# In the front batches VectorE takes the second half's subtraction in every slot

## The chip, the cores and the metric

The kernel runs on one core of a Trainium2 chip. The metric is the device time of one launch in microseconds. Before the change it was 1706.35 us, the median of three runs (1706.29 to 1714.68).

## What is computed

Two layers over 32 batches of 256 tokens with 128 features. The first is a graph attention and an FFN with quantised weights; the second, in which the change lies, is a softmax attention with 16 heads of 8 features, whose scores are damped with distance, beside a mixture of eight experts, two for each token:

```python
qkv = x @ Wqkv_w.T + Wqkv_b
q, k, v = ...                                   # 16 heads of 8 features
scores = jnp.einsum('bhsd,bhtd->bhst', q, k) / jnp.sqrt(D)
decay = jnp.exp(-jnp.abs(distance_decay[0]) * dist)
scores = scores * decay
attn = jax.nn.softmax(scores, axis=-1)
out = jnp.einsum('bhst,bhtd->bhsd', attn, v)
...
out = out + h @ Wdown[e].T * weights[:, e:e + 1]   # for each of 8 experts
```

## The kernel before, in words

The second layer handles one batch after another, and in each batch one head after another: a batch has 16 slots (`UNITS`), one for each head. Every engine has its own instruction stream, written out in this order, and the streams meet at semaphores. In slot s:

- TensorE (PE) computes the scores of head s, two halves of 128 queries by 256 keys, into one of two PSUM banks (L1527). It may do so when VectorE has done slot s - 2 (`scored_max`). Then it transposes the finished scores of head s - 2 (`LAG`) in four 128 x 128 pieces (`turn`, L1485), for which both halves must have been subtracted. Then come the slot's other operations (`SLOT_OPS`).
- VectorE (DVE) multiplies each half by the decay and takes the row maximum in the same instruction (L1767: the product goes to one of four `sc` tiles, and a second instruction reads the maximum out into `rmx`). It may do so when the scores are there and the transposes of slot s - 4 are done.
- ScalarE (ACT) does the slot's evacuations of PSUM, then the exp of the transposed scores of head s - 2 (L1591), then subtractions. A subtraction turns a half into "row maximum minus score"; exp is applied to it with scale -1.
- Who subtracts which half depends on the kind of batch. In the 7 **front batches** (`kind == FIRST`, n = 0 to 6) ACT takes the first half in every slot and the second half in the even slots (`subtract` at L1597), and DVE the second half in the odd ones (its own `subtract`, L1672, directly behind the slot's two reductions; it waits on `scored_max`, which its own reduction raises). In the 23 batches with expert tiles (`MOE`) GpSimd (POOL) subtracts both halves (L1822), in the last two (`LAST_ONES`) POOL the first and ACT the second.

The other operations of a batch, in slots (PE issues them; ACT or DVE takes the result out of the one bank `misc`, one slot later, and PE may fill that bank again only then): pv1 in 2 (the matmuls of the exponentials with the values, L1495, heads 8 to 15 of the batch before; ACT evacuates into `ot`, L1571), v in 3 (the next batch's values, DVE L1653), oT1 in 4 (DVE L1703, L1707), aT in 6 (ACT), pr in 8 (DVE L1714), nT in 9 (ACT, into `nT`, L1571), pv0 in 10 (heads 0 to 7, L1495), qk in 12 (DVE L1645), oT0 in 14. pv1 and pv0 wait for the exps of all their 8 heads. q and k of the batches ahead are split into bf16 parts: ACT's `split_a` in slot 14 (L1578), DVE's `rest_a` in 15 (L1692), ACT's `split_b` in slot 0 (L1582), DVE's `rest_b` in slot 1 (L1696); SyncE's queue then writes the parts to DRAM and stacks them for the next batch (L1339, L1347).

Where these things stand in the queues matters: an engine takes its instructions in order. In slot 0 ACT's order is exp, subtractions, `split_b`. In slot 10 it is the evacuation of nT, exp, subtractions.

POOL does no subtraction in the front batches. It scatters the rows of all tokens to the experts' regions in DRAM, 128 indirect DMAs (L1841) and eight for padding (L1860), and SyncE loads the first expert rows (L1326) when all of them have landed. Expert tiles begin in batch 7: two transposes ahead of it (L1548), whose results DVE copies (`first_tiles`, L1730) behind all of its work of batch 6; the first expert matmuls (L1463) wait for these copies.

Of the kernel before, what the change touches and what calls it, by code (L numbers as in the profile page):

```python
# [40 lines left out]
def build(nc, h, h_t, w_lr_t, att, wf_t, ln_gamma, ln_beta, w_gate_up, w_down, w_qkv_t, qk_bias, v_bias,  # L41
# [14 lines left out]
    with ctx:  # L56
# [1133 lines left out]
        def unused(n, op):  # L1190

            return isinstance(n, int) and n + AHEAD.get(op, 0) >= NB

        def use(n, op):


            if isinstance(n, int) and n == 0:
                return len(OPENING) + [o for o in MISC_OPS if o not in BEFORE].index(op)
            first = len(OPENING) - len(BEFORE) + n * NM
            if not isinstance(n, int) or n < NB - 2:  # L1200
                return first + MISC_OPS.index(op)
            first -= sum(unused(m, o) for m in range(NB - 2, n) for o in MISC_OPS)
            return first + (list(BEFORE) if n == NB else [o for o in MISC_OPS if not unused(n, o)]).index(op)
# [84 lines left out]
        FIRST, MOE, LAST_ONES = range(3)  # L1288
# [43 lines left out]
        with nc.Block() as block:  # L1332
# [233 lines left out]
            def _(act):  # L1566
                def evacuate(op, m):

                    dst = {"nT": nT, "aT": atT, "pv": ot}[op[:2]]
                    act.wait_ge(misc_full, m + 1)  # L1570
                    act.activation(dst[:, :], misc[:, 0:2 * S if op[:2] == "pv" else S], ACT.Copy).then_inc(misc_free, 1)  # L1571
# [12 lines left out]
                def tanh(n, i, j):  # L1584
                    act.wait_ge(gu_full, tile(n, i) + 1)
                    act.activation(hh[i % 2][:, :], g_bank(i, j)[:, :], ACT.Tanh, scale=0.5).then_inc(tanh_done, 1)  # L1586

                def exp(n, s):
                    u = (s - LAG) % UNITS
                    act.wait_ge(turned, n * UNITS + s - LAG + 1 + EARLY)  # L1590
                    act.activation(pt[PT[u]][:, :], T_BANK[u % 2][:, :], ACT.Exp, scale=-1.0).then_inc(exped, 1)  # L1591
# [8 lines left out]
                def body(n, j, kind):  # L1600
                    tiles = kind == MOE
                    first = isinstance(n, int) and n == 0
                    for s in range(UNITS):
                        for op in SLOT_OPS.get((s - 1) % UNITS, []):
                            m = n if s else n - 1
                            if op[:2] in ("nT", "aT", "pv") and not (first and op in BEFORE) and not unused(m, op):
                                evacuate(op, use(m, op))
                        for op, i in (TILE_OPS.get((s - 1) % UNITS, []) if tiles else []):
                            if op == "gu":
                                tanh(n, i, j)  # L1610
                        if s >= LAG or not first:
                            exp(n, s)
                        if kind == FIRST:
                            subtract(n, s, 0)
                        if kind == FIRST and s % 2 == 0 or kind == LAST_ONES:
                            subtract(n, s, 1)
                        if s == 0 and not unused(n, "v"):
                            split_b(n + 1)
                        if s == 14 and not unused(n, "qk"):
                            split_a(n + 2)  # L1620
# [19 lines left out]
            def _(dve):  # L1640
# [101 lines left out]
                def body(n, j, kind):  # L1742
                    tiles = kind == MOE
                    first = isinstance(n, int) and n == 0
                    for s in range(UNITS):
                        for op in SLOT_OPS.get((s - 1) % UNITS, []):
                            m = n if s else n - 1
                            if first and (s == 0 or op in BEFORE):
                                continue
                            if unused(m, op):  # L1750
                                continue
                            if op == "qk":
                                qk_out(m + 2, use(m, op))
                            elif op == "v":
                                v_out(1 - j, use(m, op))
                            elif op[:2] in ("oT", "pr"):
                                out_op(m, op)
                        if tiles and (s or not (isinstance(n, int) and n == FREE)):
                            for op, i in TILE_OPS.get((s - 1) % UNITS, []):
                                if op == "yx":  # L1760
                                    yx_copy(n if s else n - 1, i, j if s else 1 - j)
                        dve.wait_ge(scores, n * UNITS + s + 2)
                        dve.wait_ge(turned, n * UNITS + s - 3 + EARLY)
                        dve.sem_inc(dve_passed, 1)
                        for i in range(QT):
                            q = (s % 4) * QT + i
                            ins = dve.tensor_tensor_reduce(sc[s % 4][:, i * S:(i + 1) * S], S_BANK[s % 2][:, i * S:(i + 1) * S],  # L1767
                                                           decay[:, i * S:(i + 1) * S], 1.0, -3.0e38,
                                                           ALU.mult, ALU.max, rmx[:, q:q + 1])
                            ins.then_inc((max_first, scored_max)[i], 1)  # L1770
                        if kind == FIRST and s % 2:
                            subtract(n, s)
                        if tiles:
                            for op, i in TILE_OPS.get(s - 1, []):
                                if op == "gu":
                                    hidden(n, i, j)
                        if kind == LAST_ONES:
                            for k, m in ADD_AT.get((n - NB + LAST) * UNITS + s, []):
                                add_slot_rows(k, m)
                        if s == 1 and not unused(n, "v"):  # L1780
                            rest_b(n + 1)
                        if s == 4 and not unused(n, "nT"):
                            norm_next(n + 2)
                        if s == 15 and not unused(n, "qk"):
                            rest_a(n + 2)
                        if s == 13:
                            v = x[:, bass.ds(n * S, S)].rearrange("p (k d) -> p k d", d=D)
                            dve.tensor_tensor(v, v, ob[:, :].unsqueeze(1).broadcast_to((P, 2, D)), ALU.add).then_inc(ob_added, 1)
# [145 lines left out]
```

## Time and profile before

| | |
|---|---|
| median of three runs | 1706.35 us (1706.29 to 1714.68) |
| the profiled execution | 1712.89 us, its span 1711.1 us |
| mean granted clock of TensorE | 0.892 |
| PE busy | 1403.1 us (82%) |
| DVE busy | 1237.0 us (72%) |
| POOL busy | 888.9 us (52%) |
| ACT busy | 720.6 us (42%) |
| reductions on DVE, L1767 | 1024, 388.4 us |
| subtractions on ACT, L1597 | 200, 95.2 us, 505 ns each |
| subtractions on POOL, L1822 | 768, 385.2 us, 512 ns each |
| chain that ended last | PE 41%, DVE 12%, issue 7%, ACT 2% |

The span is the time from the first instruction to the last. Busy time of an engine is the time in which one of its instructions ran; instructions overlap at their edges, so the distance from one start to the next is often shorter than a duration. The granted clock is the share of full speed that TensorE was given. "Idle before, releaser" is the time for which an engine stood still ahead of an instruction, and what ended it. The front batches lie between 604 and 779 us of the span.

### The profile page before, as it was taken

The numbers are of one execution on the slowest core, as the hardware profiler recorded it, in microseconds if no ns is written. First come the engines' busy times: TensorE is split into PE (matmuls) and PEld (weight loads), VectorE is DVE, ScalarE is ACT, GpSimd is POOL, SyncE is SP. The second block draws the span as 40 slices with busy tenths as digits, with TensorE's granted clock in tenths as the row PEclk, the third lists the DMA queues.
The fourth block names the chain that finished last, engine by engine and source line by source line (L and its number), as shares of the span: only waits on it lengthen the run. The fifth ranks groups of instructions, "written<-read, shape, count | busy, mean of one in ns | idle before, by whom it ended". The sixth has DMA issues, their size and how long they took to land.

```text
span 1711.1 us, 40996 instructions
## 1 busy us (share of the span) xinstructions
PE 1403.1 (82%) x10969; PEld 1137.6 (66%) x10970; DVE 1237.0 (72%) x4038; ACT 720.6 (42%) x1408; POOL 888.9 (52%) x1235
## 2 busy tenths in 40 slices
PE   8893565666656178889999999999999999999976
PEld 5681344444456055558888888888888888888854
DVE  5547999999956667776777676777667677766767
ACT  2211333334223178884444444444444444444445
POOL 0001666666620476753565565566556556555645
PEclk9667888778855589989999999999999999999998
DMA  6000000000030254556555666556556656656676
GB/s 217 1 0 0 1 0 0 0 0 0 1 84 0 47 107 95 96 94 147 135 146 134 128 138 144 135 135 144 133 128 139 140 137 137 143 133 129 135 176 209
DMA packets 145859, 165.44 MB, mean 97 GB/s; under 512 B 16304, under 2 KB 95984, under 8 KB 145680
## 3 DMA queue, kind: packets, MB, share of 16 engines
q1 hardware_dynamic: 137040, 146.72, 38.0%
q0 software_dynamic: 8768, 18.11, 4.0%
q8 instruction: 23, 0.38, 0.1%
q14 instruction: 28, 0.23, 0.1%
HBM read 128.83 MB, written 35.94 MB: 96 GB/s over the span
## 4 chain that ended last, share of the span: by engine, by line
PE 41%; DVE 12%; issue 7%; ACT 2%; DMA 2%; DVEq 1%; POOL 1%; SPq 1%; POOLq 0%; ACTq 0%
PE bank L1463 13%; PE bank L1485 8%; PE bank L1495 7%; DVE sc L1767 5%; PE bank L1470 5%; PE bank L1527 4%; PE bank L1446 1%; PE bank L1442 1%; DVE yx L1724 1%; ACT pt L1591 1%; DVE hh L1685 1%; DVE at L1707 1%; POOL sc L1822 1%; ACT sc L1597 1%; DVE rmx L1767 1%
## 5 line engine op out<-in xcount | busy, mean ns | idle before, releaser
L1767 DVE CUSTOM_DVE_ANT_0 sc<-bank,decay 128x256 f32<-128x256 f32 x1024 | 388.4, 420 | 304.0 <-PE bank L1527 302.7
L1822 POOL TENSOR_SCALAR sc<-sc,rmx 128x256 f32<-128x256 f32 x768 | 385.2, 512 | 379.2 <-DVE rmx L1767 375.6
L1591 ACT ACTIVATE pt<-bank 128x512 f32<-128x512 f32 x512 | 304.7, 595 | 197.3 <-PE bank L1485 181.1
L1485 PE MATMUL bank<-ident,sc 128*128 128x128 f32 x2048 | 329.5, 280 | 20.9 <-POOL sc L1822 16.5
L1463 PE MATMUL bank<-yx,wst 128*128 128x128 f32 x2208 | 277.0, 279 | 31.5 <-DVE yx L1724 28.7
L1463 PEld LDWEIGHTS bank<-yx,wst 128*128 128x128 f32 x2208 | 257.1, 192 | 58.7 <-DVE yx L1723 43.6
L1485 PEld LDWEIGHTS bank<-ident,sc 128*128 128x128 f32 x2048 | 237.9, 142 | 62.9 <-issue 20.4
L1527 PE MATMUL bank<-kst,qst 96*128 96x256 bf16 x1024 | 200.5, 277 | 32.4 <-DMA kst<-qk_parts 17.0
L1586 ACT ACTIVATE hh<-bank 128x512 f32<-128x512 f32 x138 | 82.5, 598 | 246.4 <-PE bank L1463 246.4
L867 PE MATMUL bank<-wgu,f_xqT 128*128 128x352 f32 x256 | 114.5, 606 | 85.9 <-DVE f_hq L686 85.4
L1837 POOL DMA_INDIRECT moe_slot_rows<-yx,xr x138 | 149.3, 1082 | 28.1 <-issue 24.6
L1841 POOL DMA_INDIRECT moe_x_rows<-y,slot x128 | 124.8, 975 | 41.8 <-issue 41.5
L1470 PE MATMUL bank<-wdm,hh 128*128 x1104 | 145.8, 275 | 0.0
L867 PEld LDWEIGHTS bank<-wgu,f_xqT 128*128 128x128 f32 x256 | 61.4, 252 | 122.9 <-issue 110.1
L1527 PEld LDWEIGHTS bank<-kst,qst 96*128 96x128 bf16 x1024 | 95.0, 100 | 67.2 <-DVE rmx L1767 26.6
L1495 PE MATMUL bank<-pt,va 128*32 128x256 f32 x2048 | 130.7, 398 | 7.7 <-ACT nT L1571 5.0
L1470 PEld LDWEIGHTS bank<-wdm,hh 128*128 128x128 f32 x1104 | 134.1, 192 | 0.0
L1597 ACT ACTIVATE sc<-sc,rmx 128x256 f32<-128x256 f32 x200 | 95.2, 505 | 43.0 <-DVE rmx L1767 41.7
L814 ACT ACTIVATE f_sg<-bank 128x704 f32<-128x704 f32 x32 | 24.3, 758 | 192.7 <-PE bank L867 192.7
L1495 PEld LDWEIGHTS bank<-pt,va 128*32 128x32 f32 x2048 | 62.5, 114 | 57.1 <-issue 16.4
L1687 DVE SCALAR_TENSOR_TENSOR hh<-hh,bank 128x512 f32<-128x512 f32 x138 | 94.8, 687 | 4.8
L639 POOL TENSOR_TENSOR f_x<-f_x 128x512 f32<-128x512 f32 x16 | 27.2, 1701 | 132.5 <-DVE f_x L634 132.5
(273 smaller groups left out, 2201.9 us busy)
## 6 DMA issues: line engine op xcount, KB each, us to landing
wst<-in_w_gate_t_dram SPq DMA_DIRECT2D x141, 256.0 KB, 2.9
wst<-in_w_up_t_dram SPq DMA_DIRECT2D x141, 256.0 KB, 3.8
qk_parts<-qkp SPq DMA_DIRECT2D x32, 384.0 KB, 2.4
qst<-qk_parts SPq DMA_DIRECT2D x192, 64.0 KB
kst<-qk_parts SPq DMA_DIRECT2D x192, 64.0 KB
xr<-moe_x_rows SPq DMA_DIRECT2D x144, 65.0 KB, 2.8
xT<-in_h_t_dram SPq DMA_DIRECT2D x8, 512.0 KB, 8.5
y<-moe_slot_rows SPq DMA_DIRECT2D x8, 512.0 KB, 16.2
```

What stands on the lines that cost most here:

```text
L867: mm = pe.matmul(bank[2 * g + k][:, 0:FI], xqT[j][:, k * P:(k + 1) * P], wgu[:, g * FI:(g + 1) * FI], start=True, stop=True)
L1463: mm = pe.matmul(b[:, c * P:(c + 1) * P], wst[i % NW][:, o:o + P], yx[(i - 2) % NY][:, D:2 * D], start=True, stop=True)
L1470: mm = pe.matmul(G_BANK[:, 0:D], hh[i % 2][:, c * P:(c + 1) * P], wdm[:, bass.ds(col + c * D, D)], start=(c == 0), stop=(c == HC - 1))
L1485: mm = pe.transpose(T_BANK[u % 2][:, c * S + i * P:c * S + (i + 1) * P], sc[u % 4][:, i * S + c * P:i * S + (c + 1) * P], ident[:, :])
L1495: mm = pe.matmul(misc[i * VW:(i + 1) * VW, a * S:(a + 1) * S], va[j][:, (c * H1 + u) * VW:(c * H1 + u + 1) * VW], pt[PT[u]][:, c * S:(c + ...
L1527: mm = pe.matmul(S_BANK[s % 2][:, i * S:(i + 1) * S], qst[j][:, s * S + i * P:s * S + (i + 1) * P], kst[j][:, s * S:(s + 1) * S], start=Tr ...
L1591: act.activation(pt[PT[u]][:, :], T_BANK[u % 2][:, :], ACT.Exp, scale=-1.0).then_inc(exped, 1)
L1597: act.activation(sc[s % 4][:, i * S:(i + 1) * S], sc[s % 4][:, i * S:(i + 1) * S], ACT.Identity, scale=-1.0, bias=rmx[:, q:q + 1]).then_in ...
L1767: ins = dve.tensor_tensor_reduce(sc[s % 4][:, i * S:(i + 1) * S], S_BANK[s % 2][:, i * S:(i + 1) * S], decay[:, i * S:(i + 1) * S], 1.0, - ...
L1822: pool.tensor_scalar(sc[s % 4][:, i * S:(i + 1) * S], sc[s % 4][:, i * S:(i + 1) * S], -1.0, rmx[:, q:q + 1], ALU.mult, ALU.add).then_inc( ...
L1837: pool.indirect_dma_start(slot_rows[:, :], bass.IndirectOffsetOnAxis(ap=xr[j][i][:, D:D + 1].bitcast(U32), axis=0), yx[i % NY][:, 0:D], No ...
L1841: pool.indirect_dma_start(x_rows[:, :], bass.IndirectOffsetOnAxis(ap=slot[:, t:t + 1], axis=0), y[:, t * RW:(t + 1) * RW], None).then_inc( ...
```

## The change

Two conditions: ACT no longer takes the second half in the front batches, and DVE takes it in every slot of them. The subtractions of the second half in the slots 0, 2, 4, ... 14 of 7 batches, 56 in all, go from ACT to DVE. Each stands on DVE directly behind the reductions of its slot. The semaphores are the same, and what is computed is too.

```diff
@@ -1612,7 +1612,7 @@
                             exp(n, s)
                         if kind == FIRST:
                             subtract(n, s, 0)
-                        if kind == FIRST and s % 2 == 0 or kind == LAST_ONES:
+                        if kind == LAST_ONES:
                             subtract(n, s, 1)
                         if s == 0 and not unused(n, "v"):
                             split_b(n + 1)
@@ -1768,7 +1768,7 @@
                                                            decay[:, i * S:(i + 1) * S], 1.0, -3.0e38,
                                                            ALU.mult, ALU.max, rmx[:, q:q + 1])
                             ins.then_inc((max_first, scored_max)[i], 1)
-                        if kind == FIRST and s % 2:
+                        if kind == FIRST:
                             subtract(n, s)
                         if tiles:
                             for op, i in TILE_OPS.get(s - 1, []):
```

DVE's stream before, in batch 1: the reductions of slot 6 (tile sc2, each an ISA row with a read-out of the maximum behind it) and the beginning of slot 7 (sc3):

```order
L1767 ISA sc2,rmx<-bank,decay 128x256
L1767 ISA rmx 128x1
L1767 ISA sc2,rmx<-bank,decay 128x256
L1767 ISA rmx 128x1
L1762 REGISTER_ALU
L1767 ISA sc3,rmx<-bank,decay 128x256
```

The same place with the change:

```order
L1767 ISA sc2,rmx<-bank,decay 128x256
L1767 ISA rmx 128x1
L1767 ISA sc2,rmx<-bank,decay 128x256
L1767 ISA rmx 128x1
L1669 REGISTER_ALU
L1672 TENSOR_SCALAR sc2<-sc2,rmx 128x256
L1767 ISA sc3,rmx<-bank,decay 128x256
```

A subtraction now stands between the reductions of an even slot and those of the next. It is so in each even slot of the front; the odd ones had it already.

ACT's stream before, in slot 0 of a front batch: the exp of head 14 (pt8), both subtractions of slot 0 (sc0), `split_b` (qkp), and the exp of head 15 (pt9), for which pv1 waits:

```order
L1591 ACTIVATE pt8<-bank 128x512
L1595 REGISTER_ALU
L1597 ACTIVATE sc0<-sc0,rmx 128x256
L1595 REGISTER_ALU
L1597 ACTIVATE sc0<-sc0,rmx 128x256
L1581 REGISTER_ALU
L1582 ACTIVATE qkp<-qk 128x512
L1590 REGISTER_ALU
L1591 ACTIVATE pt9<-bank 128x512
```

With the change:

```order
L1591 ACTIVATE pt8<-bank 128x512
L1595 REGISTER_ALU
L1597 ACTIVATE sc0<-sc0,rmx 128x256
L1581 REGISTER_ALU
L1582 ACTIVATE qkp<-qk 128x512
L1590 REGISTER_ALU
L1591 ACTIVATE pt9<-bank 128x512
```

The second subtraction ahead of `split_b` is gone. PE's, POOL's and SyncE's streams are unchanged.

## Rows read from the trace of the kernel before

**Rows 1.** Windows: stretch, length, busy time (instructions) by engine, granted PE clock, DMA, GB/s
```profile
core 0: us, PE busy (x) PEld busy (x) DVE busy (x) ACT busy (x) POOL busy (x), PEclk, DMA share, GB/s
604.00:779.00 175.00, 151.48 (x1248) 102.31 (x1248) 130.21 (x603) 146.26 (x320) 112.42 (x124) 0.92 0.53 103
779.00:1711.00 932.00, 871.82 (x8075) 757.66 (x8074) 652.27 (x2515) 404.04 (x717) 534.44 (x906) 0.99 0.61 141
...
651.00:654.00 3.00, 1.72 (x11) 0.94 (x10) 2.85 (x12) 2.74 (x7) 2.44 (x2) 1.00 0.13 44
...
726.00:733.00 7.00, 6.54 (x44) 3.15 (x44) 4.12 (x18) 4.86 (x11) 3.19 (x4) 0.51 0.24 85
```

**Rows 2.** Waits from 604 to 779 us: waiting <- waited for: us, times, longest
```profile
DVE sc L1767 <- PE bank L1527: 49.6, 19, 14.8
...
ACT sc L1597 <- DVE rmx L1767: 24.9, 22, 16.0
```

**Rows 3.** Timeline of DVE: start, duration, instruction, idle time before; behind pv0, behind pv1
```profile
719.32 0.42 DVE L1767 CUSTOM_DVE_ANT_0 sc<-bank,decay 128x256 f32<-128x256 f32 x1 [2.43 <-PE bank L1527]
...
656.52 0.42 DVE L1767 CUSTOM_DVE_ANT_0 sc<-bank,decay 128x256 f32<-128x256 f32 x1 [1.60 <-PE bank L1527]
```

**Rows 4.** Timeline of PE: pv1 and pv0 of three batches, transposes ahead of a pv1
```profile
654.05 1.93 PE L1495 MATMUL bank<-pt,va 128*32 128x256 f32 x32 [0.56 <-ACT pt L1591]
...
665.77 1.93 PE L1495 MATMUL bank<-pt,va 128*32 128x256 f32 x32 [0.72 <-ACT nT L1571]
...
704.61 2.42 PE L1495 MATMUL bank<-pt,va 128*32 128x256 f32 x32
...
716.84 1.93 PE L1495 MATMUL bank<-pt,va 128*32 128x256 f32 x32 [0.72 <-ACT nT L1571]
...
728.35 1.06 PE L1485 MATMUL bank<-ident,sc 128*128 128x128 f32 x4
729.54 1.93 PE L1495 MATMUL bank<-pt,va 128*32 128x256 f32 x16
...
743.17 1.93 PE L1495 MATMUL bank<-pt,va 128*32 128x256 f32 x32 [0.72 <-ACT nT L1571]
```

**Rows 5.** Timelines of DVE (slots 7 to 9) and of ACT (slots 9, 10)
```profile
712.51 0.42 DVE L1767 CUSTOM_DVE_ANT_0 sc<-bank,decay 128x256 f32<-128x256 f32 x1
...
712.86 0.42 DVE L1767 CUSTOM_DVE_ANT_0 sc<-bank,decay 128x256 f32<-128x256 f32 x1
...
713.44 0.35 DVE L1672 TENSOR_SCALAR sc<-sc,rmx 128x256 f32<-128x256 f32 x1
713.71 0.42 DVE L1767 CUSTOM_DVE_ANT_0 sc<-bank,decay 128x256 f32<-128x256 f32 x1
...
714.72 0.42 DVE L1767 CUSTOM_DVE_ANT_0 sc<-bank,decay 128x256 f32<-128x256 f32 x1
...
716.00 0.51 ACT L1597 ACTIVATE sc<-sc,rmx 128x256 f32<-128x256 f32 x1
716.39 0.39 ACT L1571 ACTIVATE nT<-bank 128x256 f32<-128x256 f32 x1
```

**Rows 6.** Timelines of DVE and ACT ahead of pv1 at 729.54
```profile
727.11 0.42 DVE L1767 CUSTOM_DVE_ANT_0 sc<-bank,decay 128x256 f32<-128x256 f32 x1
...
727.58 0.91 ACT L1597 ACTIVATE sc<-sc,rmx 128x256 f32<-128x256 f32 x2 [0.30 <-DVE rmx L1767]
728.40 0.61 ACT L1582 ACTIVATE qkp<-qk 128x512 bf16<-128x512 f32 x1
728.92 0.57 ACT L1591 ACTIVATE pt<-bank 128x512 f32<-128x512 f32 x1
```

**Rows 7.** DVE's subtractions: shortest, median, longest ns, first and last start
```profile
L1672 DVE TENSOR_SCALAR sc<-sc,rmx x56: 352/354/562, 605.6 to 777.2; 128x256 f32<-128x256 f32 x56
```

**Rows 8.** Timeline of PE: the first expert matmuls
```profile
778.40 2.05 PE L1463 MATMUL bank<-yx,wst 128*128 128x128 f32 x16 [1.23 <-DVE yx L1730]
```

**Rows 9.** POOL's scatters (ns as in rows 7), and SyncE's first load behind them
```profile
L1841 POOL DMA_INDIRECT moe_x_rows<-y,slot x128: 954/958/1477, 575.8 to 747.3; - x128
...
765.27 0.38 SPq L1326 DMA_DIRECT2D xr<-moe_x_rows  x1
```

## The prediction

> **What bounds the kernel now.** I read the windows view first. The front batches take the stretch from 604 to 779 us, 175 us for 7 batches of 16 slots: 25 us a batch. PE is busy 151 us of it, ACT 146, DVE 130, so no engine is full, and shares of busy time decide nothing. Behind it PE is busy 872 of 932 us, and nothing that the change moves runs there [rows 1]. The waits of the front stretch show engines waiting in turn: DVE for PE's scores (49.6 us), ACT for DVE's maxima (24.9 us) [rows 2].
>
> What this order of waits does shows when one batch is followed in time. All engines meet at two points of a batch: the value matmuls pv1 (in slot 2, for the batch before) and pv0 (in slot 10). PE does nothing else in them, so DVE runs out of scores and waits, 2.43 us behind pv0, 1.60 us behind a pv1 at full clock [rows 3]. Each starts a stretch anew. A is the stretch from pv1 to pv0 (704.61 to 716.84, 12.23 us), B that from pv0 to pv1 (716.84 to 729.54, 12.70 us) [rows 4].
>
> **What ends A.** The reader is to see that pv0 starts 0.45 us behind the start of ACT's evacuation of nT (716.39), and its idle time is put down to that [rows 4, 5]. That operation stands in ACT's queue directly behind the subtraction of slot 9, started at 716.00. Could ACT have taken it earlier? A first half can be taken 0.47 us behind the start of its reduction (727.11, 727.58) [rows 6]; that of slot 9 starts at 714.72 [rows 5], so it was ready at 715.19. ACT's queue bounds A, but narrowly: DVE has a slack of **0.81 us**.
>
> **What ends B.** pv1 waits for ACT's exp at 728.92, that for split_b at 728.40, that for the two subtractions of the next batch's slot 0 at 727.58; before these ACT idles, for DVE's reduction that started at 727.11 [rows 6]. B is DVE's, **with no slack**.
>
> **The price of one subtraction on DVE.** With nothing between them, reductions follow each other after 0.35 us (712.51, 712.86). With a subtraction between them it is 0.85 (712.86, 713.71), since it waits for the maximum that DVE itself has just read out: it starts 0.58 us behind that reduction, and the next one 0.27 behind it [rows 5]. So one costs 0.85 - 0.35 = **0.50 us**; 56 of them are 28 us of DVE's time. Bounds: the longest of today's 56 took 562 ns against a median of 354 [rows 7], which makes 0.71 us; if the wait cost nothing, 0.27 would be left. I take 0.50, which has the median duration in it. The Trainium skill, VectorE: DVE Perf Modes, section The DRAIN you can't avoid, says of a chain of Vector copies that a semaphore after each costs nothing extra. By that rule a subtraction would cost 0.27 us and the sum be 1.3 us. The rows speak against it here: the wait is for the result of the instruction just ahead.
>
> **The sum.** Eight subtractions a batch move (slots 0, 2, ... 14); ACT gives back 0.41 us for each (two in 0.82, 727.58 to 728.40) [rows 6].
> - A: those of slots 4, 6 and 8 stand ahead of the reduction of slot 9, 3 x 0.50 = 1.50 us. DVE uses up its slack and becomes the bound; ACT, 1.2 us lighter, waits for it. A grows by 1.50 - 0.81 = **0.69 us**.
> - B: those of slots 12 and 14 stand ahead of the reduction of slot 0, 1.00 us. Between that reduction and split_b ACT has one subtraction less, 0.41 us. B grows by **0.59 us**.
> - Those of slots 10, 0 and 2 I cost at nothing, as they fall into DVE's waits behind pv0 and pv1. Behind pv0 DVE comes 4 x 0.50 = 2.00 us later and pv0 0.69 later, so 1.1 of 2.43 us of waiting stay. Behind pv1 it is 2.00 against 0.59: of 1.60 us 0.19 stay [rows 3]. That cover is thin; were it gone, each would cost up to 0.50.
> - PE needs slot 0's second half for the transposes ahead of pv1, and this is now DVE's too. The second reduction starts 0.35 behind 727.11 + 1.00, the subtraction 0.58 later and takes 0.35: over at 729.39. Two of four transposes follow, half of 1.06 us at the lower clock [rows 4]: 729.9, ahead of 730.13, where ACT lets pv1 start.
> - SyncE's copies of the q and k parts wait for DVE's rest_b, which comes 1.5 us later. They are for the next batch, a whole A and most of B away: nothing. POOL and its queue have no part in it.
> - 1.28 us a batch, times 7, is 9.0 us. Batch 0 is counted like the others, though it has no pv1 ahead. The last B ends otherwise: PE waits at 778.40 for DVE's copy of the first expert tile, behind all of DVE's work and none of ACT's [rows 8], so it grows by the whole 1.00: +0.4.
> - Clock: A takes 12.23 us with a short fall of TensorE's clock at its pv1, 13.63 with a long one (729.54 to 743.17, granted 0.51 from 726 to 733, the lower level of 1.2 GHz), 11.72 with none (654.05 to 665.77, granted 1.00, 2.4 GHz) [rows 1, 4]. It fell while PE waited for DVE at the end of B. Five of six B stretches of the front end with a fall; PE will wait somewhat longer in each, so I give the sixth a short one too: +0.5.
>
> Together **9.9 us**. The profiled execution took 1712.89 us (its span 1711.1), 6.5 above the median of the runs shown. The sum is a difference within its rows, and I put it on the median: 1706.35 + 9.9 = **1716.3 us**, 0.6% slower.
>
> **The rivals.**
> 1. *The clock falls long in every batch* (0.16). The rest as forecast, but the three A with a short fall and the one with none take the long form: 3 x 1.40 + 1.91 = 6.1 us in place of 0.5, 1721.9 us. For it: DVE holds PE up more at just this place. Against: DVE does so today, and only two of six are long.
> 2. *Part is absorbed* (0.18). First halves and exps come earlier from a lighter ACT, PE turns earlier, and DVE finds small gaps to close: half the price, +5, 1711.4 us. Against: DVE idles nowhere between slot 4 and pv0 in that batch but for its own results.
> 3. *The wait costs nothing* (0.04), the rule quoted above, 0.27 us each: A grows by 0.81 - 0.81 = 0, B by 0.54 - 0.41 = 0.13, times 7 is 0.9, and the last B has 0.4 more: 1.3, 1707.7 us.
> 4. *Faster* (0.05). ACT's queue ends A, so with a slack of DVE over 1.50 us A would gain what ACT gives back, 3 x 0.41 = 1.23 us, against B's 0.59: 7 x (0.59 - 1.23) = -4.5, 1701.9 us. With as much room in B, B would gain 0.41 too: 7 x -1.64 = -11.5, 1694.9 us. It decides at a slack of 1.50 us in A and 1.00 in B; the rows show 0.81 and none.
> 5. *GpSimd is held up* (0.05). POOL's scatters run beside these subtractions; after the last listed at 747.3 come eight more, to about 758, and SyncE loads the first expert rows at 765.27, behind all of them [rows 9]. If each of the some 49 subtractions added until then held a scatter by the worst excess there (1477 against 958 ns), they would end 25 us later, and with them the first expert tile comes up to 25 us late: 1731 us. The Trainium skill, SBUF — State Buffer, section Who interferes with whom, has such a rule: a Vector operation in a two-port mode, tensor_scalar among them, and GpSimd block each other on the shared port, which starves descriptor generation. Against: beside the 56 subtractions of today the scatters have a median of 958 and a minimum of 954 ns [rows 9].
>
> **How the numbers follow.** 0.52 is left for the forecast, with its own span of 6 to 14 us over the median; the price bounds of 0.27 and 0.71 us give 1.3 and 17. A measurement of this kernel tells some 0.5%, 8.5 us, from no change. Slower by more: 0.42 of the forecast's 0.52, rivals 1 and 5, and 0.02 of rival 2, in all 0.65. Within it: 0.10, 0.16, rival 3 and 0.02 of rival 4, 0.32. Faster: 0.03, the rest of rival 4. The range 1709 to 1724.5 takes in rivals 1 and 2 and leaves out 3, 4, 5 and a little of the tails.
>
> **What would show it.** DVE's subtraction counted 112 times, ACT's 144. The stretch of the front batches some 10 us longer, all behind it as long as before. An A with a clock of 1.00 at 12.4 in place of 11.7 us, B at 13.3 in place of 12.7. ACT's wait for DVE's maxima up from 24.9 to 50 us or more; DVE's for scores down from 49.6 to about 32. The forecast is wrong if A does not grow (rivals 3, 4), if the scatters lengthen (5), if subtractions on DVE stand at another distance than 0.85 us, or if time is added behind the front.

## The result, and the profile after

| | before | after |
|---|---|---|
| median, us (runs) | 1707.31 (4) | 1735.34 (4) |
| lowest to highest | 1706.29 to 1714.68 | 1733.81 to 1748.85 |
| profiled execution (its span) | 1712.89 (1711.1) | 1736.25 (1734.5) |

The ratio is 1.018, with a 95% interval of 1.013 to 1.023: 1.8% slower, where 0.6% was forecast, and outside the range. The page after counts DVE's instructions, 56 more than before (x4038), and one number that the prediction did not use: the instruction packets of queue 14, which the page of before has as "q14 instruction: 28, 0.23, 0.1%".

```profile
PE 1402.0 (81%) x10969; PEld 1131.8 (65%) x10970; DVE 1257.6 (73%) x4094; ACT 704.1 (41%) x1352; POOL 883.9 (51%) x1235
...
q14 instruction: 79, 0.65, 0.1%
```

**Where the time went.** The same two stretches are cut in both traces: from PE's first scores to the first expert batch's pv1 (the front), and from there over 23 expert batches. Windows of before, then of after:

```profile
603.12:781.89 178.77, 155.13 (x1275) 105.25 (x1276) 131.48 (x609) 147.54 (x323) 114.43 (x128) 0.92 0.52 101
781.89:1606.12 824.23, 789.43 (x7349) 694.49 (x7349) 579.63 (x2246) 351.83 (x616) 480.65 (x836) 1.00 0.61 137
```
```profile
596.09:786.68 190.59, 154.75 (x1274) 102.66 (x1275) 150.80 (x665) 131.39 (x267) 116.19 (x128) 0.94 0.50 95
786.68:1628.81 842.13, 792.75 (x7349) 694.52 (x7349) 581.65 (x2246) 351.79 (x616) 474.29 (x836) 1.00 0.60 135
```

The front took 11.8 us more. The stretch behind it, in which each engine has the same count of instructions, took 17.9 us more; the tail 0.7. This execution came to the front 7.0 us earlier: 23.4 in all. (Where the front begins varies whatever the kernel: the first pv0 stands between 607.3 and 618.7 us in the profiled executions of this document.) So the larger part lies where I had forecast nothing. The waits of DVE there, from 958 to 1628 us, name a row that before has nowhere in its expert batches, and the timeline shows one of its nine:

```profile
DVE sc L1767 <- PE bank L1527: 181.4, 122, 3.1
DVE yx L1723 <- issue: 18.5, 9, 2.3
```
```profile
1050.27 0.69 DVE L1692 TENSOR_TENSOR qk<-qk,qkp 128x512 f32<-128x512 f32 x1
1052.95 0.29 DVE L1723 COPY yx<-bank 128x128 f32<-128x128 f32 x1 [2.00 <-issue]
```

The reader is to see "issue": DVE stands for 2.0 us and waits for no semaphore. L1723 is the first instruction behind the back jump of the expert loop, which holds two batches, so one in two batches has it: its B takes 19.5 to 19.9 us in place of 18.4, the other 18.75, and all A but one 19.08 as before.

**The front** behaves much as forecast. DVE's rows in slots 6 to 9 of a batch, in which A has the long form: a subtraction 0.57 us behind its reduction (712.64, 713.21), the next reduction 0.27 behind that.

```profile
712.64 0.42 DVE L1767 CUSTOM_DVE_ANT_0 sc<-bank,decay 128x256 f32<-128x256 f32 x1
...
713.21 0.35 DVE L1672 TENSOR_SCALAR sc<-sc,rmx 128x256 f32<-128x256 f32 x1
713.48 0.42 DVE L1767 CUSTOM_DVE_ANT_0 sc<-bank,decay 128x256 f32<-128x256 f32 x1
...
716.01 0.40 DVE L1714 TENSOR_TENSOR x<-x,bank 128x256 f32 x1
716.33 0.41 DVE L1767 CUSTOM_DVE_ANT_0 sc<-bank,decay 128x256 f32<-128x256 f32 x1
```

And the end of A, on PE and then on ACT (PE's list breaks off within pv0):

```profile
703.77 3.25 PE L1495 MATMUL bank<-pt,va 128*32 128x256 f32 x32
...
716.54 0.43 PE L1439 MATMUL bank<-ident,nin 128*128 128x128 f32 x2 [1.22 <-DVE x L1714]
717.62 0.64 PE L1495 MATMUL bank<-pt,va 128*32 128x256 f32 x8
```
```profile
716.79 0.51 ACT L1597 ACTIVATE sc<-sc,rmx 128x256 f32<-128x256 f32 x1 [0.60 <-DVE rmx L1767]
717.20 0.36 ACT L1571 ACTIVATE nT<-bank 128x256 f32<-128x256 f32 x1
```

Two things now come from DVE one behind the other. PE's transposes for nT wait for its addition in slot 8 (L1714, above) and are over at 716.97. ACT waits 0.60 us for its reduction of slot 9 (716.33), subtracts at 716.79, evacuates nT at 717.20, directly behind, and pv0 follows 0.42 us later. Where ACT waits for PE in this trace, it starts 0.04 to 0.08 us behind PE's end; here it starts 0.23 behind it. So the reduction of slot 9 ends A, and the transposes would have allowed it some 0.15 us sooner. The distances are the same in all six A of this trace. Before, ACT did not wait there, and the evacuation stood behind the subtraction in its queue [rows 5].

Waits of the front, from 597 to 786 us: ACT's for DVE's maxima doubled, DVE's for scores fell [rows 2].

```profile
ACT sc L1597 <- DVE rmx L1767: 48.0, 67, 16.0
...
DVE sc L1767 <- PE bank L1527: 33.5, 15, 14.8
...
PE bank L1439 <- DVE x L1714: 7.7, 6, 1.6
```

DVE's subtraction and POOL's scatter, for [rows 7, 9]:

```profile
L1672 DVE TENSOR_SCALAR sc<-sc,rmx x112: 352/353/548, 597.9 to 782.0; 128x256 f32<-128x256 f32 x112
```
```profile
L1841 POOL DMA_INDIRECT moe_x_rows<-y,slot x128: 954/958/1452, 568.8 to 744.3; - x128
```

### The profile page after: what moved, and what is told of

It is laid out like the page before. It is cut to its first block, busy times and chain, and to the rows that moved or that the text cites. A ratio compares the mean times of both kernels' runs of the same rounds, so it can differ in the third digit from the quotient of the medians.

```text
span 1734.5 us, 41052 instructions
## 1 busy us (share of the span) xinstructions
PE 1402.0 (81%) x10969; PEld 1131.8 (65%) x10970; DVE 1257.6 (73%) x4094; ACT 704.1 (41%) x1352; POOL 883.9 (51%) x1235
## 4 chain that ended last, share of the span: by engine, by line
PE 43%; DVE 13%; issue 7%; DMA 2%; DVEq 1%; POOL 1%; SPq 1%; ACT 0%; POOLq 0%; ACTq 0%
PE bank L1463 13%; PE bank L1485 8%; PE bank L1495 7%; DVE sc L1767 5%; PE bank L1470 5%; PE bank L1527 5%; PE bank L1446 1%; PE bank L1442 1%; DVE yx L1724 1%; DVE rmx L1767 1%; DVE hh L1685 1%; DVE at L1707 1%; PE bank L1516 1%; DMA kst<-qk_parts 1%; PE bank L1476 1%
## 5 line engine op out<-in xcount | busy, mean ns | idle before, releaser
L1485 PE MATMUL bank<-ident,sc 128*128 128x128 f32 x2048 | 326.4, 279 | 19.6 <-POOL sc L1822 18.1
L1837 POOL DMA_INDIRECT moe_slot_rows<-yx,xr x138 | 142.7, 1034 | 28.4 <-issue 24.0
L1841 POOL DMA_INDIRECT moe_x_rows<-y,slot x128 | 126.6, 989 | 45.8 <-issue 45.5
L1495 PE MATMUL bank<-pt,va 128*32 128x256 f32 x2048 | 135.4, 409 | 2.5 <-ACT pt L1591 1.5
L1597 ACT ACTIVATE sc<-sc,rmx 128x256 f32<-128x256 f32 x144 | 72.9, 506 | 64.3 <-DVE rmx L1767 63.5
```

The lines of the kernel that those rows point to most:

```text
L1485: mm = pe.transpose(T_BANK[u % 2][:, c * S + i * P:c * S + (i + 1) * P], sc[u % 4][:, i * S + c * P:i * S + (c + 1) * P], ident[:, :])
L1495: mm = pe.matmul(misc[i * VW:(i + 1) * VW, a * S:(a + 1) * S], va[j][:, (c * H1 + u) * VW:(c * H1 + u + 1) * VW], pt[PT[u]][:, c * S:(c + ...
L1837: pool.indirect_dma_start(slot_rows[:, :], bass.IndirectOffsetOnAxis(ap=xr[j][i][:, D:D + 1].bitcast(U32), axis=0), yx[i % NY][:, 0:D], No ...
L1841: pool.indirect_dma_start(x_rows[:, :], bass.IndirectOffsetOnAxis(ap=slot[:, t:t + 1], axis=0), y[:, t * RW:(t + 1) * RW], None).then_inc( ...
```

## The experiments

One table for all, worked out from the starts of pv0 and pv1 in each profiled execution: means of the first six B and six A, the last B, the 23 expert batches, and the packets of queue 14. "Loop at" is the place of the expert loop's first instruction in DVE's stream, counted in the built program; that loop has 328 instructions. The change adds 50 ahead of it: 24 subtractions (8 in the code of batch 0, 16 in the front loop), the increment that goes with each, and 2 more. The ratio is to the kernel before, timed beside each; where a kernel has one run, its time stands there (the kernel before: some 1707 us).

| kernel | loop at | B | A | last B | 23 expert batches | packets | ratio (95%) |
|---|---|---|---|---|---|---|---|
| before | 1146 | 12.58 | 12.65 | 13.87 | 863.06 | 28 | |
| the change | 1196 | 13.21 | 13.74 | 14.78 | 881.14 | 79 | 1.018 (1.013 to 1.023) |
| e1_before_pad50 | 1196 | 12.53 | 12.56 | 15.50 | 879.10 | 79 | 1.008 (1.005 to 1.011) |
| e2_before_pad150 | 1296 | 12.54 | 12.92 | 15.51 | 875.75 | 79 | 1.008 (1.004 to 1.011) |
| e3_change_pad100 | 1296 | 13.11 | 14.16 | 14.79 | 879.34 | 79 | 1.015 (1.011 to 1.019) |
| e4_before_pad25 | 1171 | 12.58 | 12.58 | 13.87 | 878.88 | 78 | one run, 1730.0 us |
| e5_before_pad256 | 1402 | 12.52 | 12.50 | 13.87 | 864.07 | 30 | 1.004 (1.002 to 1.006) |
| e6_change_pad206 | 1402 | 14.21 | 14.09 | 14.90 | 863.69 | 40 | 1.014 (1.010 to 1.018) |
| e10_change_placed | 1246 | 13.33 | 14.10 | 14.78 | 863.34 | 29 | 1.008 (1.005 to 1.010) |
| e11_before_pad128 | 1274 | 12.65 | 12.19 | 15.71 | 863.56 | 29 | one run, 1706.3 us |
| e12_slots468 | 1246 | 12.53 | 13.24 | 15.50 | 864.27 | 29 | one run, 1720.6 us |
| e13_slots12_14 | 1246 | 13.78 | 13.29 | 17.50 | 863.91 | 30 | one run, 1728.8 us |
| e14_slots0_2_10 | 1246 | 12.16 | 12.07 | 15.05 | 863.53 | 29 | 0.999 (0.997 to 1.002) |
| e15_before_later | 1146 | 12.16 | 11.47 | 16.32 | 863.16 | 28 | 0.998 (0.996 to 1.000) |
| e16_change_later | 1246 | 12.65 | 11.29 | 19.13 | 863.22 | 29 | 1.000 (0.998 to 1.003) |
| e17_later_0_2_10 | 1246 | 12.10 | 11.48 | 29.88 | 863.93 | 29 | 0.997 (0.995 to 1.000) |

**Where the time behind the front comes from.** The theory: the added code moves the expert loop in DVE's stream, and from its new place the loop's instructions are fetched anew in each pass. The rival: the front leaves something behind (a later scatter, a busier queue). The edit is N increments of a semaphore that nobody waits for, ahead of all batches:

```diff
+                for _ in range(50):
+                    dve.sem_inc(dve_passed, 1)
                 batches(dve, body, first_tiles, last_tile)
```

*e1_before_pad50*, the kernel before with N = 50:

> The kernel before, with 50 semaphore increments added to DVE's stream ahead of the first front batch, where DVE waits 14.8 us for scores. Nothing else changes, but DVE's expert loop then starts at instruction 1196 of its stream as in the changed kernel, in place of 1146. Theory 1 (place of the loop in DVE's stream): the front stays at its 165.3 us from the first pv0 to the first pv1 of the expert batches; the expert batches grow by 17 to 18 us in all, with a 2 us idle of DVE once in two batches at the loop's jump back; about 1.010 of the kernel before. Theory 2 (the front's new timing carries into the expert batches, through the phase of queues or DMAs): nothing grows, 1.000.

The front was that of before, and the expert batches 16.0 us longer, with the stall of the change. It needs no subtraction moved. DVE's waits from 958 to 1628 us:

```profile
DVE sc L1767 <- PE bank L1527: 181.2, 123, 3.1
DVE yx L1723 <- issue: 18.6, 9, 2.2
```

*e2_before_pad150* (the kernel before, N = 150) and *e3_change_pad100* (the change, N = 100) both put the loop at 1296:

> The kernel before, with 150 semaphore increments at the same place; the expert loop starts at 1296. Theory 1: if blocks of 256 instructions count, this place is harmless again, and the time is that of the kernel before, 0.997 to 1.003. Rival: the increments themselves, or any later place, cost; then it is at least as slow as with 50.

> The changed kernel with 100 increments at the same place, so that its expert loop too starts at 1296. Theory 1: the expert batches are back at 824 us for 22 of them (18.39 and 19.08 us for the halves), no 2 us idle, and what is left is the front's 11 to 12 us: 1.006 to 1.008 of the kernel before. Theory 2: still 1.017.

Both kept 79 packets and the long expert batches. That 150 further are as bad as 50 was against what I expected of them; the place matters, but not by the rule I had in mind.

*e4_before_pad25* (N = 25) and *e5_before_pad256* (N = 256):

> The kernel before with 25 increments, the expert loop at 1171. Theory 1 says that there is a threshold between 1146 and 1196 and nothing in between: either all of the 17 us or none. A cost that grows with the number of added instructions would give some 9 us.

> The kernel before with 256 increments ahead of the front, DVE's expert loop at instruction 1402 = 1146 + 256. Theory 1a (what counts is the place modulo a block of 256 instructions): the expert batches are as before, 18.39 and 19.08 us for the halves, some 28 instruction packets in place of 79, and the time is 0.998 to 1.002 of the kernel before. Theory 1b (anything that moves the loop from its place, or makes the stream longer, costs): 1.007 to 1.010 as with 25, 50 and 150.

25 instructions cost as much as 50, 15.8 us: a threshold, not a price for each. 256 gave the expert batches back, at 864.07 us and 30 packets, so the total length of the code is not the cause. e5's ratio of 1.004 fits another source, the increments themselves. They follow each other after 0.093 us, 24 us in all, ahead of DVE's first reductions, where DVE has 14.8 us of waiting to cover them. PE waits there for 10 us, where it is 0.63 in the kernel before and 0.64 with up to 150 increments.

```profile
605.61 0.61 PE L1527 MATMUL bank<-kst,qst 96*128 96x256 bf16 x2 [10.01 <-DVE rmx L1767]
```

*e6_change_pad206*, the change with N = 206, loop at 1402 as in e5:

> The changed kernel with 206 increments, its expert loop at 1402 too. Theory 1a: the 17 us of the expert batches go and only the front's growth stays, 11 to 12 us, 1.006 to 1.008 of the kernel before. Theory 1b: 1.014 to 1.018.

The expert batches came back, but the front's loop (at 955 then) stalled at its own back jump, here in the timeline of DVE, and two B took 15.9 and 16.4 us. So the stall belongs to any loop at a bad place. The front's was at a good one in the change, at 749.

```profile
681.74 0.42 DVE L1767 CUSTOM_DVE_ANT_0 sc<-bank,decay 128x256 f32<-128x256 f32 x1 [2.43 <-issue]
...
739.94 0.42 DVE L1767 CUSTOM_DVE_ANT_0 sc<-bank,decay 128x256 f32<-128x256 f32 x1 [2.60 <-issue]
```

*e10_change_placed* is the change with 50 increments between the two loops, in DVE's code of the first expert batch. *e11_before_pad128* is the kernel before with N = 128.

```diff
+                        for _ in range({2: 5, 3: 5, 4: 5, 5: 5, 6: 5, 7: 5, 8: 5, 9: 5, 10: 5, 11: 5}.get(s, 0) if tiles and isinstance(n, int) else 0):
+                            dve.sem_inc(dve_passed, 1)
```

> The change, with 50 increments of a semaphore that nobody waits for spread over VectorE's code of the first expert batch (5 a slot, slots 2 to 11), behind the front loop and ahead of the expert loop. The front loop stays where the change has it (instruction 749 of VectorE's stream), the expert loop starts at 1246 in place of 1196. Theory (where the loop's code starts decides whether VectorE's instructions are fetched again in each pass): 23 expert batches in 863 to 865 us as before, not 881; no idle time 'issue' of 2 us ahead of L1723; some 30 instruction packets in place of 79; the front as with the change, 176 to 178 us from the first pv0 to the first expert pv1; so 11 to 13 us above the kernel before, ratio 1.006 to 1.008. Rival (the expert batches are longer because of what the front leaves behind, or because of the code's total length, which is now longer still): they stay at 879 to 881 us and the ratio at 1.016 to 1.018.

> The kernel before with 128 increments ahead of the front, so that the expert loop starts at instruction 1274 in place of 1146. Theory with blocks of 128 instructions: the loop touches as many blocks as before, so 23 expert batches in 863 to 865 us, and 28 to 31 instruction packets. Theory with blocks of 256 instructions: it stands half a block off, and is as long as with 50 or 150 increments, 875 to 880 us, with some 79 packets.

Both came out by the theory. With the change's subtractions all in place and 50 useless instructions more, the expert batches took 863.34 us, and the median fell from 1735.34 to 1719.72 us. And 128 is as harmless as 256. The expert loop was good at 1146, 1246, 1274 and 1402, and bad at 1171, 1196 and 1296. These starts fit a rule in which the start within a period of 128 instructions counts (good at 122, 94, 122 and 122; bad at 19, 44 and 16). The packets of queue 14 are of 8,192 bytes, and one carries 128 instructions: 128 more of them add one packet to the 28 (e11), 256 more add two (e5).

The trace also has the time of each packet. From 958 to 1628 us, while the expert loop runs, the kernel before has none. The change has 45 there:

```profile
q14 instruction: 45, 0.37, 0.2%
```

They are five in each pass of the loop. In one pass they start at 1043.99, 1050.94, 1053.36, 1057.20 and 1089.13 us. DVE's back jump stands at 1049.96, the second packet ends at 1051.41, and DVE begins L1723 at 1052.95. So the code of the loop is loaded anew in every pass, and a load falls into the stall.

**The sizes in the front.** Three kernels give DVE part of the eight subtractions alone, with the expert loop at 1246; slots not named stay with ACT. With the two semaphores of before, ACT and DVE would raise the same one, and PE's wait could be met by either; such versions (e7_slots468_pad238, e8_slots12_14_pad242) have no time. In these three a third semaphore counts the slots for PE. The lines of e12_slots468:

```diff
-                        if kind == FIRST and s % 2 == 0 or kind == LAST_ONES:
+                        if kind == FIRST and s % 2 == 0 and s not in (4, 6, 8) or kind == LAST_ONES:
                             subtract(n, s, 1)
...
-                        if kind == FIRST and s % 2:
+                        if kind == FIRST and (s % 2 or s in (4, 6, 8)):
                             subtract(n, s)
```

> The kernel before, with the second-half subtractions of slots 4, 6 and 8 alone given to VectorE (81 increments in the first expert batch keep the expert loop at 1246, where it should run as before). The prediction's term for A: each of the six A stretches (pv1 to pv0) grows by 3 x 0.50 less VectorE's slack of 0.81 us, 0.69 us, and B not at all (12.6 us), so the front by 4 to 5 us. With the whole change A grew by 1.1 us: if three subtractions alone give 1.1 too, the slack was smaller or the price higher than I took (a slack of 0.4, or 0.64 each); if they give 0.7, the rest comes from how A begins once B is longer. Expert batches 863 to 865 us.

At a full clock A took 12.41 to 12.66 us, 0.8 more than the 11.72 of before; after a long fall 14.2 to 14.4 against 13.63, 0.7 more. PE's rows, from the end of one A to the end of the next, show its wait for DVE's addition ahead of pv0 in this kernel too:

```profile
747.19 0.43 PE L1443 MATMUL bank<-ident,nin 128*128 128x128 f32 x2 [1.19 <-DVE x L1718]
748.27 1.93 PE L1499 MATMUL bank<-pt,va 128*32 128x256 f32 x32
760.93 1.93 PE L1499 MATMUL bank<-pt,va 128*32 128x256 f32 x32 [0.56 <-ACT pt L1595]
772.26 0.43 PE L1443 MATMUL bank<-ident,nin 128*128 128x128 f32 x2 [1.15 <-DVE x L1718]
773.34 1.93 PE L1499 MATMUL bank<-pt,va 128*32 128x256 f32 x32
```

The same with (12, 14) is e13_slots12_14:

> The kernel before, with the second-half subtractions of slots 12 and 14 alone given to VectorE (85 increments in the first expert batch, expert loop at 1246). The prediction's term for B: 2 x 0.50 with no slack, and ScalarE keeps the second subtraction of slot 0 ahead of split_b, so B (pv0 to pv1) grows by the whole 1.00 us, from 12.6 to 13.6, and A stays at its 12.2 (short fall of the clock) and 13.6 (long fall) us, with perhaps more of the long ones. The front then grows by 7 us, up to 9 with the clock. Rival: if part is absorbed, B grows by 0.5. Expert batches 863 to 865 us.

B grew by 1.20 (forecast 1.00), and TensorE's clock fell at the end of each: the six pv1 took 2.97 to 3.64 us, where 1.93 is the time at full clock. Its last B has 17.50: PE waited 2.10 us for the first expert tile, and its sixteen expert matmuls ran 3.78 us where they took 2.05 [rows 8].

With (0, 2, 10) it is e14_slots0_2_10:

> The kernel before, with the second-half subtractions of slots 0, 2 and 10 alone given to VectorE (81 increments in the first expert batch, expert loop at 1246). These three the prediction costs at nothing, since they fall into VectorE's waits behind pv0 and pv1, and ScalarE has 0.41 us less between the reduction of slot 0 and split_b. If that is right and split_b ends B, B shrinks by 0.41 us (12.6 to 12.2) and A stays: 7 x 0.41 = 2.9 us less, some 1704 us where before has 1707, ratio 0.998. Rival (the cover is thin, and the wait of the value transposes for slot 0's second half now bounds B): B stays at 12.6 or grows by up to 0.5, ratio 1.000 to 1.002. Expert batches 863 to 865 us in both.

B fell by 0.42 us, and the four A at a full clock took 11.71, 11.74, 11.95 and 11.96, where before has 11.72: the three are free or nearly so, and split_b's relief is a gain. The ratio does not show it (0.999, the interval holds 1).

**Is it the wait or the number of operations?** *e15_before_later* postpones DVE's subtraction past the first reduction of the next slot, in the kernel before; *e16_change_later* does so in e10_change_placed, for all slots but the last.

```diff
                             ins.then_inc((max_first, scored_max)[i], 1)
-                        if kind == FIRST and s % 2:
+                            if kind == FIRST and i == 0 and s and ((s - 1) % 2):
+                                subtract(n, s - 1)
+                        if kind == FIRST and s == UNITS - 1:
                             subtract(n, s)
```

> The kernel before; VectorE's second-half subtraction of each odd slot is placed behind the first reduction of the next slot in place of directly behind its own maximum (slot 15's stays where it is); nothing changes engine, the counts of instructions are the same. Theory for the price (0.50 us for a subtraction, of which 0.23 is the wait for the maximum just read out, and 0.27 the work): each postponed one gives 0.23 us back; A, which ScalarE's queue ends, gains nothing directly; B, which VectorE's reductions end, has two of them (slots 11 and 13) ahead of the reduction of slot 0: 12.6 to 12.15, 7 x 0.46 = 3.2 us less, some 1704 us, ratio 0.998. If the 0.23 is no wait for the result but the engine's own gap, nothing moves: B 12.6, ratio 1.000. Rival: first halves come 0.27 us later in the slots behind, and ScalarE's exps with them, so A grows by some 0.3 us and the ratio is 1.000 to 1.001. Expert batches 863 to 865 us.

> The change, with VectorE's second-half subtraction of each slot but the last behind the first reduction of the next slot (slot 15's in place), and the 50 increments in the first expert batch (front loop at 749, expert loop at 1246, as in e10_change_placed). Theory (the front's 11 to 14 us are the price of 0.50 for each subtraction, half of it the wait for VectorE's own maximum, plus a clock that falls long because TensorE waits for VectorE): each of the 15 postponed subtractions costs 0.27 in place of 0.50. A: three more than before, 0.81, against the same 0.81 of slack and 0.28 that the odd ones give back (A of e15_before_later was 11.44 without a fall of the clock): 11.5 to 12.0. B: two more than the 12.14 of e15_before_later, 0.54, less 0.41 that ScalarE is spared ahead of split_b: 12.2 to 12.3. So the front shrinks from 179 us (e10_change_placed) to 163 to 168 and the ratio from 1.0075 to between 0.999 and 1.003. Rival (the front grew because VectorE's queue has 56 operations more, whatever they wait for): A and B give back only what 0.23 us a subtraction of the odd slots is worth, as in e15_before_later, some 9 us or less, with the long falls of the clock left: 170 us or more, ratio 1.004 or more.

In e15_before_later the subtraction starts 0.35 us behind that reduction, with its read-out (it was 0.58 where it waited for its own maximum [rows 5]), and the next reduction follows 0.27 us later:

```profile
699.15 0.43 DVE L1767 CUSTOM_DVE_ANT_0 sc<-bank,decay 128x256 f32<-128x256 f32 x1
699.50 0.08 DVE L1767 DVE_READ_ACCUMULATOR2_ANT rmx<- 128x1 f32 x1
699.50 0.35 DVE L1672 TENSOR_SCALAR sc<-sc,rmx 128x256 f32<-128x256 f32 x1
699.77 0.42 DVE L1767 CUSTOM_DVE_ANT_0 sc<-bank,decay 128x256 f32<-128x256 f32 x1
```

The 0.23 us were the wait. B came to 12.16 as expected. A was to gain nothing and gained 0.25 against the full-clock form; the clock fell in none of the six batches (granted 1.00 from 620 to 750 us, 0.93 from 629 to 768 in before):

```profile
620.00:750.00 130.00, 112.92 (x1016) 77.73 (x1016) 101.77 (x479) 116.44 (x256) 92.48 (x105) 1.00 0.53 101
```

e16 has the change's 112 subtractions on DVE, and against e10_change_placed its B fell from 13.33 to 12.65 and its A from 14.10 to 11.29, with one fall of the clock. Its six batches of front took 18.1 us less (132.55 against 150.64 from the first pv0 to the last front pv1). The rival, the number of operations, would have left 170 us for the whole front; it took 162.76, of which 19.13 are the last B. The ratio is 1.000. B is 0.35 us above the expected range, A 0.2 below.

*e17_later_0_2_10* joins e15 and e14:

> A version meant to be below both kernels: e15_before_later (VectorE's subtractions postponed behind the next slot's first reduction) with the second halves of slots 0, 2 and 10 given to VectorE as in e14_slots0_2_10 (expert loop at 1246). If the two gains add: B 12.14 less up to 0.41 in six batches, A 11.44, so up to 2.5 us less than e15_before_later in the front batches; but the last B, in which TensorE waited there for the rows of the first expert tile until 760.52, ends with that load and not with the front, so of the gain little may reach the end: ratio between 0.996 and 0.998. Rival (reductions of slots 0 to 3 and 10 and 11 now bound, or the first expert tile's load bounds the whole stretch): the ratio is that of e15_before_later, 0.998, or above it.

Its ratio to the kernel before is 0.997, its interval just below 1 (0.9945 to 0.9999); e15's is 0.998 (0.9960 to 1.0001). The two can't be told apart. The medians are 1705.1 and 1702.4 us beside 1707.0 and 1707.4 of before. A and B were those of e15. The profiled execution was the longest of its twelve, and shows what bounds the last B once the front is shorter. POOL's row, then PE's wait for the first expert rows:

```profile
742.55 0.97 POOL L1849 DMA_INDIRECT moe_x_rows<-y,slot  x1 [9.52 <-issue]
```
```profile
775.70 0.48 PE L1552 MATMUL bank<-ident,xr 128*128 128x128 f32 x1 [11.87 <-DMA xr<-moe_x_rows]
```

## Why the prediction was wrong

- **The step that failed** is "Behind it PE is busy 872 of 932 us, and nothing that the change moves runs there", and with it "all behind it as long as before". No operation was moved there, and 17.9 us were lost there all the same. e1 makes 16.0 us of that loss with no subtraction moved, and e10 removes it with all of them moved. The change's 50 instructions shift the expert loop by 50 places. Costing a change by its operations alone left out that its code has a length. None of the five rivals had it.
- **The mechanism of that loss.** Shown is: a threshold, harmless shifts of 128 and 256, packets of 128 instructions, five of them in each pass of a slow loop and none in a fast one, 2.0 us of idle DVE at each back jump with such a load in it. My reading is that a loop which touches three blocks of 128 runs from what is held, and one that touches four does not. The seven starts fit this if each block boundary lies 41 to 62 places off my count: then 328 instructions from 1146, 1246, 1274 and 1402 touch three, from 1171, 1196 and 1296 four. The front's own loop bears it out: with the change it has 322 instructions; from 749 it touches three and had no stall, from 955 (e6) four and had one. From 849 (e3) it had none, which narrows the offset to 47 to 62. Why three are held and four are not is open. The Trainium skill, Runtime: NRT & Kernel Launch, section Instruction fetch mechanics, has the rule: a taken branch whose target lies outside the window that is held forces a fetch before execution goes on. The trace agrees, with the stall and a packet behind the back jump. The section also states blocks of 256 instructions and a window of two of them; here a packet of queue 14 has 128 and the period is 128, so the measurement decides on the block.
- **The price of a subtraction**, 0.50 us, was right: 0.57 and 0.27 in the trace, and DVE's way from slot 3 to slot 9 grew by 1.65 us in the mean (forecast 1.50). e15 and e16 show that 0.23 of it is the wait. Rival 3 is out: the rule quoted with it from the Trainium skill (VectorE: DVE Perf Modes, section The DRAIN you can't avoid) is stated of a chain of copies and does not carry over to a wait on the result of the instruction just ahead.
- **B**, "grows by 0.59": it grew by 0.63, and its parts alone gave 1.20 (forecast 1.00) and -0.42 (forecast -0.41).
- **A**, "0.69": the path was the one named, DVE's reduction of slot 9, then ACT's subtraction, the evacuation of nT and pv0. Alone, in e12, A grew by 0.7 to 0.8 at equal clock. In the whole change the mean grew by 1.09. Its one A with a granted clock of 1.00 took 13.09 us, where I had named 12.4; 0.31 us of that is an idle time of DVE ahead of L1714 with no releaser, the rest is open. The long ones took 13.85 to 14.21 us against 13.61 and 13.63, less than 0.69 more. So most of the mean's growth is that more A have the long form: three times the 1.40 us between short and long are 4.2 of the six A's 6.5 us, by estimate.
- **The clock**, "+0.5": this is the term of the front that was mis-sized, and rival 1 came in part. Five pv1 of six took 2.88 to 3.47 us in the change; before, two took 3.6 and three 2.4 to 2.7. The front grew by 11.2 us in the change, 13.2 in e3 and 14.1 in e10, from the first pv0; 9.9 was forecast, and 15.5 for rival 1. The opposite case, e15, gains more than its B and A terms for the same reason.
- **Slots 10, 0 and 2** at nothing: right, with the thin cover as reckoned. DVE's wait behind pv0 was 1.30 us in the change (forecast 1.1), behind the one pv1 at full clock 0.21 (forecast 0.19).
- **The last B** plus 1.00: it has 0.91. One pair of executions does not show this term, though: with the front of before, the last B took 13.87 us in before, e4 and e5, and 15.50 to 15.71 in e1, e2 and e11.
- Rivals 2 and 4 are out, as A and B grew in full. Rival 5 is out: the scatters kept their median of 958 ns, and all 128 took 126.6 us where they took 124.8.

With the shift undone, e10 lies within the forecast's range: 1.0075 (1.0046 to 1.0104), where 9.9 us are 1.006. Its front was then still some 4 us above the forecast in the profiled execution: 1.0 of that is B's, some 3.4 A's and the clock's.

## What to carry to other kernels

Count the instructions that an edit adds ahead of a loop on the same engine, in the built program, and look at the packets of the instruction queue and at "issue" waits behind the back jump; a loss that a useless increment ahead of the loop brings or takes away is not in the operations. When an engine must use a result it has just read out, put another operation between: that was worth half of the subtraction's price here, and more where the wait also costs TensorE its clock. And a front made shorter ends in the next wait: here the last B, for the scattered rows.

## What was unexpected of the hardware

- 25 increments of a semaphore in VectorE's stream made a loop behind them 1.8% longer (863.06 to 878.88 us), while 128 and 256 did not.
- POOL's chain of 128 scatters has one pause in each of the 16 traces, without a releaser, and always ahead of the 114th: 3.14 us in e15 and e16, 3.21 in before, 7.25 in the change, 9.52 in e17, 10.16 in e10. Its cause was not tried; no packet of an instruction queue falls into it.
- How a small change of B goes with the clock: at a B of 13.78 (e13) it fell each time, at 12.58 (before) in five of six, long in two, and at 12.16 in none (e15) or two (e14). What decides between those is open.
